# High and low parts of the last layer's and the category weights kept in DRAM, and x's low part made by VectorE

**Trace summary.** One profiled execution on the slowest core, in us unless ns is written; L12 is line 12 of the kernel. 1 busy time (PEld: TensorE's weight loads), 2 busy tenths in 40 slices (PEclk: granted clock), 3 DMA queues, 4 the chain that ended last, 5 costly groups with the idle time before them and its releaser, 6 DMA issues. The chain is left out here.

```text
span 2829.4 us, 32312 instructions
## 1 busy us (share of the span) xinstructions
PE 2723.2 (96%) x11960; PEld 2241.9 (79%) x11960; DVE 1220.2 (43%) x1592; ACT 617.0 (22%) x940; POOL 1281.2 (45%) x1027
## 2 busy tenths in 40 slices
PE   7999999997999999999799999999979999999997
PEld 5888888876788888887588888887858888888776
DVE  4222322479522322248952222224885222222487
ACT  3111111142411111114331111112332111111233
POOL 6444444435544444443454444444336444444530
PEclk9999999998999999999999999999989999999998
DMA  4111111111311111111131111111112111111100
GB/s 160 60 45 44 45 44 44 45 63 45 120 45 45 44 45 44 44 45 65 51 113 45 45 44 45 44 44 59 64 60 90 45 45 44 44 45 68 52 1 30
DMA packets 82250, 153.61 MB, mean 54 GB/s; under 512 B 7414, under 2 KB 7926, under 8 KB 82166
## 3 DMA queue, kind: packets, MB, share of 16 engines
q1 hardware_dynamic: 82166, 152.49, 15.2%
HBM read 144.09 MB, written 8.39 MB: 54 GB/s over the span
## 5 line engine op out<-in xcount | busy, mean ns | idle before, releaser
L356 POOL TENSOR_TENSOR w_hi_a<-raw_a,ones_col 128x512 fp32r<-128x512 f32 x160 | 178.6, 1116 | 1190.3 <-PE ps L469 1177.9
L1062 DVE TENSOR_TENSOR prod<-ps,act 128x512 f32<-128x512 f32 x256 | 176.7, 690 | 1044.0 <-PE ps L469 941.7
L467 PE MATMUL ps<-z_hi,w_lo_a 128*128 128x512 f32 x1280 | 505.1, 395 | 25.2 <-DVE z_lo L1174 10.9
L468 PE MATMUL ps<-z_lo,w_hi_a 128*128 128x512 f32 x1280 | 503.2, 393 | 0.0
L469 PE MATMUL ps<-z_hi,w_hi_a 128*128 128x512 f32 x1280 | 502.6, 393 | 0.0
L467 PE MATMUL ps<-z_hi,w_lo_b 128*128 128x512 f32 x1152 | 448.6, 389 | 0.0
L468 PE MATMUL ps<-z_lo,w_hi_b 128*128 128x512 f32 x1152 | 448.2, 389 | 0.0
L469 PE MATMUL ps<-z_hi,w_hi_b 128*128 128x512 f32 x1152 | 448.1, 389 | 0.0
L467 PE MATMUL ps<-p_hi,w_lo_c 128*128 128x512 f32 x1024 | 399.2, 390 | 0.0
L469 PE MATMUL ps<-p_hi,w_hi_c 128*128 128x512 f32 x1024 | 398.5, 389 | 0.0
L468 PE MATMUL ps<-p_lo,w_hi_c 128*128 128x512 f32 x1024 | 398.4, 389 | 0.0
(11 more groups left out here) (148 smaller groups left out, 3283.5 us busy)
## 6 DMA issues: line engine op xcount, KB each, us to landing
raw_b<-Wi_in SPq DMA_DIRECT2D x16, 1024.0 KB, 7.3
raw_a<-Wi_in SPq DMA_DIRECT2D x16, 1024.0 KB, 5.1
raw_c<-Wo_in SPq DMA_DIRECT2D x16, 1024.0 KB, 5.0
raw_a<-sWi_in SPq DMA_DIRECT2D x16, 1024.0 KB, 5.1
raw_b<-sWi_in SPq DMA_DIRECT2D x16, 1024.0 KB, 7.3
raw_c<-sWo_in SPq DMA_DIRECT2D x16, 1024.0 KB, 5.0
wide<-xT_in SPq DMA_DIRECT2D x8, 1024.0 KB, 5.8
wide<-g_in SPq DMA_DIRECT2D x4, 2048.0 KB, 10.0
```

Source lines behind the costliest of these rows:

```text
L356: ins = pool.tensor_tensor(part(w_hi, s), part(raw, s), ones, ALU.mult)
L467: pe.matmul(dst, w[1], v[0], start=first, stop=False)
L468: pe.matmul(dst, w[0], v[1], start=False, stop=False)
L1062: dve.tensor_tensor(prod[:, s % 2, :], ps[:, L_BANK + s % 2, :], act2[:, s % 2, :], ALU.mult).then_inc(p_ready, 1)
```

**Timings so far.**

| | before |
|---|---|
| time, median of 3 runs | 2832.63 us (2831.79 to 2835.19) |
| span of the profiled execution | 2829.4 us, 32312 instructions |
| TensorE matmuls busy | 2723.2 us, 96% |
| VectorE busy | 1220.2 us, 43% |
| ScalarE busy | 617.0 us, 22% |
| GpSimd busy | 1281.2 us, 45% |
| DMA | 153.61 MB, mean 54 GB/s; HBM read 144.09 MB, written 8.39 MB |

**Reference program.**

```
W = L0_weight[category_id]                      # 512 x 512, one of 64, chosen per batch row
x = x + (x @ W + b)
x = x + (x @ A.T) @ B.T + emb                   # rank 16, chosen per batch row
x = x + w0 * expert_ffn(x) + w1 * shared_ffn(x) # gated, D_FF 2048; w0, w1 from the first token
# last layer
ctx   = causal_ema(x, tau_ctx)                  # h = alpha * h + b_t along the sequence
wg    = sigmoid([x, ctx] @ Wg.T + bg);  gated = x * wg
h1    = gelu(x @ Wn1.T + bn1);          mod = 0.5 + sigmoid(h1 @ Wn2.T + bn2)
traces   = causal_ema(gated * mod[d], tau[d])   # d = 0, 1
temporal = sum_d traces[d] * blend[d]
gate  = sigmoid(temporal @ Wtemp.T + btemp);  soma = gelu(x @ Wsoma.T + bsoma)
x = x + layernorm((soma * gate) @ Wout.T) * gamma + beta
```

**Patch.** The parts of Wsoma, the two halves of Wg, Wtemp, Wout and of the two batch rows' category weights (the identity is added to those) are made once, during the first block: GpSimd splits them in halves of 256 rows between its feed-forward refills, in `trace`, `c_hi` and `c_lo` as staging, and SyncE stores them to two DRAM tensors, `pre_hi` and `pre_lo`. The parts of row 0's category weight are stored from the slot where they are made. In each block SyncE then loads the finished parts into `w_hi` and `w_lo` of the slot: Wsoma and the first half of Wg in quarters of 128 columns, as TensorE lets go of each quarter, the others whole. The raw slots are no longer used in the last layer, so the next block's first expert weights are loaded earlier. VectorE, not GpSimd, makes the low part of x (`x_lo`), ahead of the layer norm of the first half and ahead of `z_tiles(0)`. The first block is written out apart from the loop over blocks in every engine's program.

The declarations of the semaphores and the places where only `Fori(0, NBLK - 1)` becomes `body(0, True)` and `Fori(1, NBLK - 1)` are cut from the diff.

```diff
@@ -54,15 +54,14 @@
-SETS = NG + 1
-SLOT_LOADS = NG + 2
+SETS = NG
+SLOT_LOADS = NG
+PRE = 5
 SET_SPLITS = SETS * KT
...
-CAT_AT, A0_AT, B0_AT, C0_AT, SETS_AT = 0, KT, 2 * KT, 3 * KT, 4 * KT
-TEMP_AT = SETS_AT + NG * 2 * KT
-WOUT_AT = TEMP_AT + KT
-SPLITS = WOUT_AT + KT
+A0_AT, B0_AT, C0_AT, SETS_AT = 0, KT, 2 * KT, 3 * KT
+SPLITS = SETS_AT + (NG - 1) * 2 * KT
...
@@ -180,6 +182,11 @@
+        pre_hi = nc.dram_tensor("pre_hi", (PRE + BATCH, P, KT, D), F32).ap()
+        pre_lo = nc.dram_tensor("pre_lo", (PRE + BATCH, P, KT, D), F32).ap()
+        SOMA, WGX, CTXW, TEMP, WOUT = range(PRE)
+        UNITS = 2 * (PRE + 1)
+
         block = ctx.enter_context(nc.Block())
@@ -212,6 +219,20 @@
                 matrix(2, t["W0"][bass.ds(cat, 1), :, :].rearrange("a k n -> (a k) n"))
+
+            def split_part(src, which, half, n, wait_n):
+                if wait_n is not None:
+                    sp.wait_ge(part_split, wait_n)
+                sp.dma_start(trace[:, :, :], src).then_inc(part_loaded, ONE_DMA)
+                at = slice(2 * half, 2 * half + 2)
+                sp.wait_ge(part_split, n + 1)
+                for pre, staged in ((pre_hi, c_hi), (pre_lo, c_lo)):
+                    sp.dma_start(pre[which if isinstance(which, slice) else bass.ds(which, 1), :, at, :].rearrange("a p k n -> (a p) k n"),
+                                 staged[:, at, :].bitcast(F32)).then_inc(part_stored, ONE_DMA)
+
+            def whole(slot, which, loaded):
+                for pre, w in ((pre_hi, w_hi), (pre_lo, w_lo)):
+                    sp.dma_start(w[slot][:, :, :].bitcast(F32), pre[which, :, :, :]).then_inc(loaded, ONE_DMA)
@@ -255,6 +276,8 @@
             sp.wait_ge(cat_split, KT)
+            for pre, w in ((pre_hi, w_hi), (pre_lo, w_lo)):
+                sp.dma_start(pre[PRE, :, :, :], w[2][:, :, :].bitcast(F32)).then_inc(cat_stored, ONE_DMA)
             expert_part(2, expert, 0)
@@ -268,31 +291,64 @@
                 expert = load_id(2, row, 4)
-                with sp.Fori(1, GROUPS) as g:
+                last_steps = blk * FFN_STEPS + (NG - 1) * STEPS
+
+                def part_pair(g, src):
+                    for half in range(2):
+                        split_part(src(half), g - 1, half, (g - 1) * 2 + half, (g - 1) * 2 + half if half else None)
+
+                def expert_loads(g):
                     sp.wait_ge(up_split, blk * SET_SPLITS + g * KT)
...
                     expert_part(2, expert, g * D)
-                with sp.Fori(0, GROUPS) as g:
+
+                def shared_loads(g):
                     sp.wait_ge(up_split, blk * SET_SPLITS + g * KT + GROUPS * KT)
...
                     matrix(2, t["sWo"][bass.ds(g * D, D), :])
-                sp.wait_ge(up_split, blk * SET_SPLITS + NG * KT)
-                matrix(0, t["WsomaT"])
-                matrix(1, t["WgT"][0:D, :])
-                sp.wait_ge(down_split, blk * SET_SPLITS + NG * KT)
-                matrix(2, t["WgT"][D:2 * D, :])
-                sp.wait_ge(up_split, blk * SET_SPLITS + SETS * KT)
-                matrix(0, t["WtempT"])
-                matrix(1, t["WoutT"])
+
+                if isinstance(blk, int) and blk == 0:
+                    for g in range(1, GROUPS):
+                        expert_loads(g)
+                        part_pair(g, lambda half: t["L3T"][g - 1, half * 2 * P:(half + 1) * 2 * P, :].rearrange("(k p) n -> p k n", p=P))
+                    for g in range(0, GROUPS):
+                        shared_loads(g)
+                        if g + GROUPS <= PRE:
+                            part_pair(g + GROUPS, lambda half: t["L3T"][g + GROUPS - 1, half * 2 * P:(half + 1) * 2 * P, :].rearrange("(k p) n -> p k n", p=P))
+                        elif g + GROUPS == PRE + 1:
+                            cat = load_id(0, 1, 63)
+                            for half in range(2):
+                                split_part(t["W0"][bass.ds(cat, 1), half * 2 * P:(half + 1) * 2 * P, :].rearrange("a (k p) n -> p (a k) n", p=P),
+                                           slice(PRE + 1, PRE + 2), half, 2 * PRE + half, 2 * PRE + half if half else None)
+                    sp.wait_ge(part_stored, UNITS * 2 * ONE_DMA)
+                    sp.wait_ge(cat_stored, 2 * ONE_DMA)
+                else:
+                    with sp.Fori(1, GROUPS) as g:
+                        expert_loads(g)
+                    with sp.Fori(0, GROUPS) as g:
+                        shared_loads(g)
+
+                for i in range(KT):
+                    sp.wait_ge(l_done, last_steps + (KT + i + 1))
+                    for pre, w in ((pre_hi, w_hi), (pre_lo, w_lo)):
+                        sp.dma_start(quarter(w[1], i).bitcast(F32), pre[WGX, :, :, i * P:(i + 1) * P]).then_inc(wgx_loaded, ONE_DMA)
+                    sp.wait_ge(h_done, last_steps + (KT + i + 1))
+                    for pre, w in ((pre_hi, w_hi), (pre_lo, w_lo)):
+                        sp.dma_start(quarter(w[0], i).bitcast(F32), pre[SOMA, :, :, i * P:(i + 1) * P]).then_inc(soma_loaded, ONE_DMA)
+                sp.wait_ge(out_done, last_steps * KT + STEPS * KT)
+                whole(2, CTXW, ctxw_loaded)
                 if nxt:
...
                     cat, lang, expert1 = load_id(0, row1, 63), load_id(1, row1, 3), load_id(2, row1, 4)
-                    sp.wait_ge(down_split, blk * SET_SPLITS + SETS * KT)
-                    cat_weight(cat)
+                    sp.wait_ge(up_split, blk * SET_SPLITS + NG * KT)
+                    expert_part(0, expert1, 0)
+                    expert_part(1, expert1, 0)
+                    sp.wait_ge(down_split, blk * SET_SPLITS + NG * KT)
+                    expert_part(2, expert1, 0)
@@ -300,12 +356,15 @@
                     load_x(0, row1, j1)
-                    sp.wait_ge(temp_split, blk * KT + KT)
-                    expert_part(0, expert1, 0)
-                    sp.wait_ge(wout_split, blk * KT + KT)
-                    expert_part(1, expert1, 0)
-                    sp.wait_ge(cat_split, blk * KT + 2 * KT)
-                    expert_part(2, expert1, 0)
+                sp.wait_ge(soma_done, blk * (HV * KT) + HV * KT)
+                whole(0, TEMP, temp_loaded)
+                sp.wait_ge(wgx_done, blk * HV + HV)
+                whole(1, WOUT, wout_loaded)
+                if nxt:
+                    sp.wait_ge(wg_done, blk * (HV * KT) + HV * KT)
+                    for pre, w in ((pre_hi, w_hi), (pre_lo, w_lo)):
+                        sp.dma_start(w[2][:, :, :].bitcast(F32),
+                                     pre[bass.ds(row1 + PRE, 1), :, :, :].rearrange("a p k n -> (a p) k n")).then_inc(cat_loaded, ONE_DMA)
                     sp.wait_ge(tp_lo_ready, blk * (HV * KT) + HV * KT)
...
@@ -360,18 +420,34 @@
-            def cat_weight(blk):
-
-                pool.wait_ge(raw_loaded[2], blk * (SLOT_LOADS * ONE_DMA) + ONE_DMA)
+            def cat_weight():
+
+                pool.wait_ge(raw_loaded[2], ONE_DMA)
                 for i in range(KT):
...
                     pool.tensor_tensor(diag, diag, ident[:, :], ALU.add).then_inc(cat_diag, 1)
-                    pool.wait_ge(cat_diag, blk * KT + (i + 1))
-                    split([2], i, blk, CAT_AT + i, cat_split)
-
-            def x_lo(h, blk):
-                pool.wait_ge(x_hi_ready, blk * HV + h + 1)
-                pool.tensor_tensor(half(z_lo, h), xs(h), half(z_hi, h).bitcast(F32), ALU.subtract).then_inc(x_lo_ready, 1)
+                    pool.wait_ge(cat_diag, i + 1)
+                    pool.tensor_tensor(quarter(w_hi[2], i), quarter(raw[2], i),
+                                       ones_col[:, :].unsqueeze(2).broadcast_to([P, KT, P]), ALU.mult).then_inc(cat_hi, 1)
+                    pool.wait_ge(cat_hi, i + 1)
+                    pool.tensor_tensor(quarter(w_lo[2], i), quarter(raw[2], i), quarter(w_hi[2], i).bitcast(F32), ALU.subtract).then_inc(cat_split, 1)
+
+            def part(g, half):
+
+                n = (g - 1) * 2 + half
+                pool.wait_ge(part_loaded, (n + 1) * ONE_DMA)
+                if g == PRE + 1:
+                    for kk in range(2):
+                        at = (2 * half + kk) * P
+                        diag = trace[:, kk, at:at + P]
+                        pool.tensor_tensor(diag, diag, ident[:, :], ALU.add).then_inc(cat_diag, 1)
+                    pool.wait_ge(cat_diag, KT + 2 * half + 2)
+                if n >= 2:
+                    pool.wait_ge(part_stored, (n - 1) * 2 * ONE_DMA)
+                at = slice(2 * half, 2 * half + 2)
+                pool.tensor_tensor(c_hi[:, at, :], trace[:, :, :], ones_col[:, :].unsqueeze(2).broadcast_to([P, 2, D]), ALU.mult).then_inc(part_hi, 1)
+                pool.wait_ge(part_hi, n + 1)
+                pool.tensor_tensor(c_lo[:, at, :], trace[:, :, :], c_hi[:, at, :].bitcast(F32), ALU.subtract).then_inc(part_split, 1)
@@ -387,6 +463,7 @@
                 pool.wait_ge(y_done, blk * (HV * KT) + HV * KT)
+                pool.wait_ge(cat_stored, 2 * ONE_DMA)
```

(84 more changed lines are left out.)

**Predicted.** In each block's last layer TensorE was taken as bound by VectorE, and VectorE by GpSimd beside it. Gains of 46 + 10 + 5 - 2 = 59 us, and a few more, gave 2770 us, 8 times in 10 between 2757 and 2790.

**After the run.** The edit saved 2.2% of the run time.

| | before | after |
|---|---|---|
| time, median | 2832.29 us | 2771.87 us (2770.25 to 2772.39, 4 runs) |
| ratio to before | | 0.978, 95% interval 0.9768 to 0.9792 |
| span of the profiled execution | 2829.4 us | 2770.6 us |
| TensorE matmuls busy | 2723.2 us | 2712.5 us |
| VectorE busy | 1220.2 us | 1112.5 us |

What follows compares the result with a forecast made beforehand.

Steps and rivals of the forecast that it cites:

- The wait for the hidden layer's low part: Last layer, line 1133: TensorE's 46.1 us wait over four blocks for one low part of VectorE goes entirely.
- Slow clock behind that wait: After the line 1133 wait: 2.8 us lost in 6.9 us at 0.60, some 10 us gained over four blocks.
- The trace inputs beside GpSimd's low part of x: Last layer: inputs fall from 5.55 to 1.42 us, VectorE's new subtraction costs 2.3; nets 5 us over three blocks.
- The second half of x's low part on VectorE: Last layer: 2 us given back in the sum for VectorE making this second half.
- "A few more" for the multiply by the tanh gate: Last layer: this multiply, also stretched, gives a few us more beyond the 59 us sum.
- The loads: Loads grow, each with at least 12 us before use, except soma pieces, whose last quarter comes free about 6 us ahead.
- The strongest way to a slower kernel: Last layer's entrance: late soma pieces cost TensorE some 20 us per block, then slow clock; about 2855 us; slower overall 0.05.
- The extra splits in the first block: Block 0: the extra split work falls into GpSimd's idle time in the feed-forward groups.

**Why the time fell, and where the prediction was right and where not.**

**The main cause.** In the last layer of each block VectorE is the engine that TensorE waits for, and VectorE was held up by GpSimd, which split weights beside it. The splits and VectorE's instructions of that stage read SBUF, and such instructions stand in each other's way, though neither needs the other's result. Two inputs of a trace (a trace is one of the last layer's running averages) took 1.42 us with GpSimd idle and 3.23 us beside the splits. Three runs carry this:

- Put back into the changed kernel, as work whose results no engine uses, the same kind of reading operations brought the time from 2771.87 to 2830.14 us, within 0.2% of the kernel before (2833.24 us beside it), and TensorE's wait for the hidden layer's low part from nothing to 52.8 us.
- GpSimd work of about the same busy time that writes SBUF and reads next to none left 2772.55 us, and the scans at 1.27 us.
- The old kernel with only the splits of Wtemp, Wout and the category weight cut to a column took 2776.45 us, 56.8 us less than before, with nothing kept in DRAM.

So what pays is that GpSimd reads no SBUF while VectorE is critical. Keeping the parts in DRAM is the means by which the weights still get there.

The Trainium skill says the same as a rule, in "SBUF — State Buffer", section "Who interferes with whom": VectorE and GpSimd share a pair of SBUF ports, a VectorE instruction with two SBUF inputs contends with a GpSimd instruction that reads SBUF and not with one that only writes it, and the later one blocks until the earlier is done. The traces agree. The run with GpSimd work that only writes left the scans at 1.27 us, where reading work made them 1.80. When GpSimd's low part of x (4.57 us) had begun 0.25 us ahead, a pair of VectorE's trace inputs ended 1.22 us after it, though alone the pair takes 1.42. It goes the other way too: GpSimd's copy of a weight quarter, 1.04 us otherwise, took 3.10 us when it began 0.10 us behind a subtraction of VectorE (kernel before):

```profile
44.30 2.29 DVE L966 TENSOR_TENSOR z_lo<-acc,z_hi 128x2048 fp32r<-128x2048 f32 x1 [1.98 <-ACT z_hi L739]
```

```profile
44.40 3.10 POOL L356 TENSOR_TENSOR w_hi_a<-raw_a,ones_col 128x512 fp32r<-128x512 f32 x1
```

And an input in PSUM makes the difference. In the kernel before, these are 256 VectorE products with one input in PSUM and 256 subtractions with both in SBUF, all in the feed-forward groups, where GpSimd splits weights about 44% of the time (minimum, median, maximum ns):

```profile
L1062 DVE TENSOR_TENSOR prod<-ps,act x256: 677/692/693, 54.2 to 2673.2; 128x512 f32<-128x512 f32 x128
```

```profile
L1068 DVE TENSOR_TENSOR p_lo<-prod,p_hi x256: 691/1012/1573, 57.2 to 2674.8; 128x512 fp32r<-128x512 f32 x128
```

The first never exceed 0.69 us, though 164 of them ran beside a split for over 0.3 us; the second reach 1.57.

**Total.** The forecast was 2770 us with 2757 to 2790 around it, and 2771.87 us was measured. That it came out so near was partly luck: what was given back for one step was some 10 us too small, and a gain of at least 7.3 us was left out, and the two nearly cancelled.

**The wait for the hidden layer's low part, 46.1 us, all taken off: right.** Before, GpSimd's splits held VectorE up ahead of it. The changed kernel shows no such wait. VectorE reached that subtraction at 644.37 us of the first block, 17.2 us sooner than before, and the wait had been 12.4 us there.

**Slow clock behind that wait, about 10 us: right within what can be read.** TensorE's busy time fell by 10.7 us in all, including some clock lost anew in another place. In the old kernel with those splits cut to a column, where that wait was gone and the larger others of the last layer stood as before, it fell by 11.0 us (2723.2 to 2712.2). When the reading work was put back into the changed kernel, it rose by 8.8 us.

**The trace inputs beside GpSimd's low part of x, 5.55 to 1.42 us, against 2.3 us of new work for VectorE; net 5 us: right in mechanism, about right in size.** The inputs took 1.42 us and the new subtraction 2.29. TensorE's wait for the temporal low parts fell by 2.7 us only (10.9 to 8.2). With x's low part on VectorE in the better order the kernel took 6.9 us less than with it on GpSimd, both halves together; that wait was 6.6 us against 10.9.

**The second half of x's low part on VectorE, 2 us given back: the step that failed.** Its place cost 12 us. The 2 us stood without a reason; who waited right behind this subtraction was not asked. That was TensorE: it waits for the z tiles before the output products (they free the PSUM banks), and had waited 0.2 us for them in all before. The 2.29 us subtraction ahead of the tiles became a wait of 2.7 us in three blocks, and behind each the granted clock fell to the level of 1.2 GHz for a while (a mean of 0.53, 0.58 and 0.66 over 3.5 us). With it moved behind the tiles, the kernel took 2759.59 us, 12.3 us less.

**A wait that the sum didn't have.** GpSimd's splits of Wsoma and Wg reached into the start of the last layer and stretched VectorE's preparation of its input; TensorE waited 7.3 us for it in four blocks. The same step of the first block, before and after:

```profile
575.83 1.52 DVE L1104 TENSOR_TENSOR z_lo<-acc,z_hi 128x512 fp32r<-128x512 f32 x1
```

```profile
577.06 0.69 DVE L1189 TENSOR_TENSOR z_lo<-acc,z_hi 128x512 fp32r<-128x512 f32 x1
```

That wait is gone too, and it hid most of the mistake above. With only the splits of Wtemp, Wout and the category weight cut it had stayed at 7.3 us; it went in every run that loads ready parts of Wsoma and Wg.

**"A few more" for the multiply by the tanh gate: not seen as such.** Behind the long wait four of these multiplies took 5.77 us in the first block, about 1.4 us each, and in the changed kernel each takes 0.69 us. No row shows TensorE waiting for it, and no run took it by itself:

```profile
662.93 5.77 DVE L1138 SCALAR_TENSOR_TENSOR wide<-act,acc 128x512 f32<-128x512 f32 x4
```

**The loads: right that they cost nothing.** The strongest way to a slower kernel was that the small pieces of the soma weights would come some 20 us late. They landed in 3.1 to 3.4 us (medians), and TensorE shows no wait for them, though traffic grew from 153.61 to 198.69 MB. The extra splits in the first block sit where GpSimd was idle in the feed-forward groups, and no wait grew there. At the start of the kernel TensorE stood still 20.3 us in the first 100 us, against 18.8 before. One of these waits only changed its name: before, 3.7 us for a low part of VectorE, which ended 0.14 us ahead of TensorE's start; after, 4.4 us put down to "issue", though the same low part ends 0.10 us ahead of TensorE's start. Waits for issue apart from it fell from 10.7 to 9.0 us.

**What to carry to other kernels.**

Look at the mean duration of the critical engine's instructions by stage before asking what they compute: if the same shape takes 1.4 us here and 3.2 us there, find what runs beside it. GpSimd work that reads SBUF has to be placed where VectorE has slack, even if nobody waits for its results; repeated preparation can be done once in such a place and loaded later. And when work is moved to an engine with free time, check what waits directly behind the spot: 2.3 us there became 4 us in each of three blocks, and a swap of two lines gave them back.

**What the runs showed that I had not expected.**

A GpSimd memset, which reads nothing, left VectorE's scans and two-input operations alone, but it did hold up VectorE's copies: the copy of 128x2 elements took 0.79 us on average beside memsets and 0.16 us with GpSimd idle. All copies of that line in the changed kernel, then in the run with memsets (minimum, median, maximum ns):

```profile
L1247 DVE COPY carry<-trace x32: 157/162/168, 624.4 to 2733.4; 128x2 f32<-128x2 f32 x16, 128x2 f32 x16
```

```profile
L1270 DVE COPY carry<-trace x32: 159/166/3346, 624.4 to 2734.3; 128x2 f32<-128x2 f32 x16, 128x2 f32 x16
```

The longest took 3.35 us, as long as several memsets of 0.52 us. For 256 elements that fits waiting for a turn better than sharing a rate, though no run here took the two apart. The section of the Trainium skill named above states that copies and casts can enter modes that use the shared ports and then contend with GpSimd; this row agrees.
